# Gathers that begin when every direct load has landed

## What was changed

SyncE issues w1 and w2 right behind the identity, ahead of the dense values and the small constants, and waits for no gather. GpSimd waits for all four of these loads before its first gather. VectorE's waits for the dense values and the small constants move from its start to their first uses.

```diff
--- before.py
+++ after.py
@@ -256,12 +256,10 @@
         def _(sp):
             sp.dma_start(places_sb[:, :], places).then_inc(places_loaded, 16)
             sp.dma_start(ident[:, :], eye).then_inc(eye_loaded, 16)
+            sp.dma_start(w1_sb[:, :, :], w1).then_inc(w1_loaded, 16)
+            sp.dma_start(w2_sb[:, :, :], w2).then_inc(w2_loaded, 16)
             sp.dma_start(cap_dense[:, :], dense).then_inc(dense_loaded, 16)
             sp.dma_start(small_sb[:, :], small).then_inc(small_loaded, 16)
-
-            sp.wait_ge(gathered[1], 16 * UNIT)
-            sp.dma_start(w1_sb[:, :, :], w1).then_inc(w1_loaded, 16)
-            sp.dma_start(w2_sb[:, :, :], w2).then_inc(w2_loaded, 16)
             sp.wait_ge(y_ready, nbatch)
             sp.dma_start(out.rearrange("b w -> w b"), y_row[:, :]).then_inc(y_stored, 16)
             sp.wait_ge(y_stored, 16)
@@ -269,6 +267,11 @@
         @block.gpsimd
         def _(pool):
             pool.wait_ge(row_of_ready, 1)
+
+            pool.wait_ge(w1_loaded, 16)
+            pool.wait_ge(w2_loaded, 16)
+            pool.wait_ge(dense_loaded, 16)
+            pool.wait_ge(small_loaded, 16)
             for u, (first, n) in enumerate(units):
                 for g in range(first, first + n):
                     pool.indirect_dma_start(
@@ -492,6 +495,9 @@
 
                 dve.wait_ge(dots_act, rounds_upto(b))
                 dve.wait_ge(dots_dve, rounds_upto(b))
+                if b == 0:
+
+                    dve.wait_ge(dense_loaded, 16)
                 for h in range(NHALF):
                     i = slice(h * NFIELD // NHALF, (h + 1) * NFIELD // NHALF)
                     nc.vector.transpose(
@@ -522,6 +528,9 @@
             def take_layer1(b):
 
                 dve.wait_ge(layer1_done, b + 1)
+                if b == 0:
+
+                    dve.wait_ge(small_loaded, 16)
                 nc.vector.tensor_tensor(sum1[:, b, 0:outs1[b]], layer1_psum(b), small_parts[samples[b]][0],
                                         ALU.add).then_inc(sum1_ready, 1)
 
@@ -548,8 +557,6 @@
             for b, (first, n) in enumerate(batch):
                 if n < NROW:
                     nc.vector.memset(dots[b][:, n:, :], 0.0)
-            dve.wait_ge(dense_loaded, 16)
-            dve.wait_ge(small_loaded, 16)
             for stage, at in stages:
                 if stage == "rows":
                     take_rows_t(at)
```

## What the kernel has to compute

```python
e = jnp.stack([tbl_0[ids[:, 0]], ..., tbl_31[ids[:, 31]]], axis=1)   # [2048, 32, 256]
dots = jnp.einsum('bnd,bmd->bnm', e, e)
z = dots[:, iu, ju]                                                 # pairs i < j: 496
h = jnp.concatenate([z, dense_ctx], axis=1)                         # 512
h = jnp.maximum(h @ W_top1 + b_top1, 0.0)                           # 512
h = jnp.maximum(h @ W_top2 + b_top2, 0.0)                           # 256
y = h @ W_top3
```

## The kernel as it stood

| what | value |
|---|---|
| time, median of 3 runs (lowest to highest) | 157.22 us (157.1 to 157.23) |
| span of the profiled execution, slowest core (3) | 156.1 us |
| spans of cores 0, 1, 2 | 151.9, 155.3, 152.0 us |
| spans of cores 5, 6, 7 | 93.4, 94.7, 92.4 us |
| busy on core 3: PE, PEld, DVE, ACT, POOL | 64.3, 48.3, 33.2, 24.8, 60.8 us |
| core 3, first gather starts | 3.09 us |
| core 4, first VectorE copy from gp to dots (L488) | 19.54 us |
| core 3, chain that ended last: another core or an unknown queue | 51% of the span |

### Profiler output for the unedited kernel

One profiled execution on the slowest core, in us unless ns is written; L12 is line 12 of the kernel. 1 busy time (PEld: TensorE's weight loads), 2 busy tenths in 40 slices (PEclk: granted clock), 3 DMA queues, 4 the chain that ended last, 5 costly groups with the idle time before them and its releaser, 6 DMA issues.

```text
span 156.1 us, 2173 instructions; the slowest of 8 cores (92.4 to 156.1 us)
## 1 busy us (share of the span) xinstructions
PE 64.3 (41%) x920; PEld 48.3 (31%) x920; DVE 33.2 (21%) x98; ACT 24.8 (16%) x72; POOL 60.8 (39%) x68
## 2 busy tenths in 40 slices
PE   0070520000200100000000006988997999798974
PEld 0050410000100000000000004765875687567762
DVE  1010000000000000000001011274457344747461
ACT  3010000001000000000001002241454233433531
POOL 2777777777777777777750000000000000000000
PEclk9999999999999999999999999999999999999999
DMA  3859963333433343333430000000000000000000
GB/s 34 207 125 231 307 169 119 101 101 113 112 112 101 101 113 114 108 101 103 112 117 4 0 0 0 4 0 4 0 4 2 0 4 2 4 0 0 4 4 0
DMA packets 3948, 10.69 MB, mean 68 GB/s; under 512 B 1377, under 2 KB 1506, under 8 KB 3810
## 3 DMA queue, kind: packets, MB, share of 16 engines
q0 software_dynamic: 3072, 8.39, 19.2%
q1 hardware_dynamic: 866, 2.16, 5.5%
HBM read 10.54 MB, written 0.00 MB: 68 GB/s over the span
## 4 chain that ended last, share of the span: by engine, by line
another core or an unknown queue 51%; PE 27%; DVE 12%; issue 7%; DMA 1%; ACT 0%; DVEq 0%
PE gp L308 10%; PE xp L289 7%; DVE rows_t L481 4%; PE mlp L328 4%; DVE square L497 3%; DVE dots L488 3%; PE mlp L358 2%; DMA places_sb<-places 1%; PE mlp L340 1%; DVE feat L509 1%; PE gp L328 1%; PE mlp L347 0%; DVE feat_t L519 0%; PE mlp L368 0%
## 5 line engine op out<-in xcount | busy, mean ns | idle before, releaser
L274 POOL DMA_INDIRECT rows<-table,row_of x64 | 60.6, 948 | 19.6 <-issue 17.0
L308 PE MATMUL gp<-rows_t 128*64 128x64 f32 x512 | 26.7, 245 | 61.2 <-DVE rows_t L481 31.0
L308 PEld LDWEIGHTS gp<-rows_t 128*64 128x64 f32 x512 | 20.8, 152 | 68.9 <-issue 33.6
L289 PE MATMUL xp<-ident,rows 128*128 128x128 f32 x128 | 24.0, 316 | 25.3 <-issue 16.5
L488 DVE COPY dots<-gp 32x128 f32<-32x128 f32 (+2 forms) x34 | 9.7, 285 | 91.0 <-remote 73.0
L289 PEld LDWEIGHTS xp<-ident,rows 128*128 128x128 f32 x128 | 15.9, 158 | 29.6 <-issue 27.6
L424 ACT COPY rows_t<-xp 128x512 f32<-128x512 f32 (+1 forms) x17 | 9.7, 573 | 67.6 <-remote 39.3
L431 ACT COPY dots<-gp 32x128 f32<-32x128 f32 (+2 forms) x34 | 8.5, 249 | 53.3 <-remote 46.0
L481 DVE COPY rows_t<-xp 128x512 f32<-128x512 f32 (+1 forms) x16 | 10.8, 675 | 16.6 <-issue 7.7
L328 PE MATMUL mlp<-w_sb,feat_t 128*64 128x256 f32 (+1 forms) x80 | 6.9, 341 | 1.6 <-DVE feat_t L519 1.6
L497 DVE STREAM_TRANSPOSE square<-dots 128x256 f32<-128x256 f32 x10 | 5.6, 603 | 0.5
(11 more groups left out here) (33 smaller groups left out, 15.3 us busy)
## 6 DMA issues: line engine op xcount, KB each, us to landing
rows<-table,row_of POOLq DMA_INDIRECT x64
w_sb<-w SPq DMA_DIRECT2D x1, 1024.0 KB
w_sb<-w SPq DMA_DIRECT2D x1, 512.0 KB
small_sb<-small SPq DMA_DIRECT2D x1, 432.0 KB, 4.4
ident<-eye SPq DMA_DIRECT2D x1, 64.0 KB, 3.4
cap_dense<-dense SPq DMA_DIRECT2D x1, 40.5 KB, 3.4
places_sb<-places SPq DMA_DIRECT2D x1, 32.5 KB, 1.8
y<-y_row SPq DMA_DIRECT2D x1, 1.0 KB
```

The costliest lines, as they stand in the source:

```text
L274: pool.indirect_dma_start(out=rows[:, g, :], out_offset=None, in_=table[:, :], in_offset=bass.IndirectOffsetOnAxis(ap=row_of[:, g:g + 1].b ...
L289: done = nc.tensor.transpose(xp[u % NXP][:, h, c, :], rows[:, first + h, c * P:(c + 1) * P], ident[:, :])
L308: done = nc.tensor.matmul(gp[r % 2][q:q + PAIR, at:at + PAIR], x, x, start=(c == 0), stop=(c == NCHUNK - 1))
```

## On the chip

| kernel | median | lowest to highest |
|---|---|---|
| before | 157.22 us | 157.1 to 157.46 us, 4 runs |
| changed | 167.31 us | 166.88 to 167.57 us, 4 runs |

The account below looks back on a forecast made before the run. The prediction took a stall on one die, not any engine, as the bound. With the stall dissolved, core 4's 97.5 us plus about 8 us, and about 1 us above the span, gave 106 us, range 101 to 168.

Parts of the forecast that it names:

- the limit: Whole kernel: a stall on one die, not any engine; core 4 ends at 97.5 us, core 3 at 156.1 us.
- the less likely case: Stalled die: gathers alone keep the stall up, it only moves; 157.2 plus about 9, 166 us; slower given 0.35.
- The step that failed: Weight loads beside gathers on the DMA engines: their overlap starts the stall; without it all cores end like core 4, 106 us.
- its rival: Stalled die: gathers alone sustain the stall, which lasts 60 us beyond the weight loads; 166 us; slower given 0.35.
- The wait: GpSimd before its first gather: 2.16 MB of direct loads must land first, adding 7 to 10 us on every core.

## Review

### Why the prediction was wrong

The changed kernel is slower because GpSimd's gathers start 10.16 us later (13.25 against 3.09 us on the slowest cores), and the end of the stalled die hangs on the end of the gathers: it comes 74.9 us after the last one, as it came 75.4 us after it before. With the four waits of GpSimd taken out and the new order of the loads left in, the kernel took 157.77 us, beside 157.50 us for the kernel before.

The prediction read the limit rightly: one die stalls, the other ends at about 95 us, and what counts is whether the change dissolves the stall. It also named the way in which it came out: the gathers alone keep the stall up, it only moves, and the time is 166 us. Measured were 167.31 us. It held this for the less likely case, and its range of 101 to 168 us holds the measured time only because it spans both.

The step that failed is the cause of the stall. The prediction said that it begins where weight loads and gathers share the DMA engines, since both fell on the stretch from 10 to 20 us, and concluded that a burst which no longer meets the gathers leaves nothing to stall on. That was one coincidence in time. With no load of the weights at all the kernel took 157.89 us and stalled as before. The trace of the kernel before held a warning, which the prediction used for its rival alone: the rate was back at that of the gathers by 23 us, and the stall went on for 70 us more, through nothing but gathers.

What the stall looks like: on one die TensorE's signals reach ScalarE and VectorE late, by 66 us for the first four groups on core 3 of the kernel before, and TensorE itself is let on one instruction at a time. It takes the gathers: with as many bytes in direct loads of consecutive rows from SyncE, every core ran through and the kernel took 86.94 us. It doesn't take the other die: four cores alone took 156.93 us. It outlives the gathers: when TensorE began only after all of them had landed, one die ended at 147 to 150 us and the other was held until 91 to 95 us and ended at 152 to 158 us. Gathers spaced 1.44 instead of 1.21 us apart cut what trails them from 15.8 to 2.7 us, as a queue would. That it is a queue is inferred, and what it holds is not shown by any row. The spans of the executions come from records that the profiler takes while they run, and no run shows whether the stall is there without it. So the cause of the stall itself stays open beyond this: it goes with the gathers and not with the loads of the weights.

The Trainium skill, Perfetto Trace Analysis, section "Summary: the profiler window per engine type", says that a TensorE row ends at an estimate and that the passing on of its semaphore lies outside the row. The trace agrees: nothing on core 3 fills the time from the matmuls' end at 18.75 us to the start of both copies at 84.75 us, and the wait is put down to a releaser that the profile doesn't know. An end that is an estimate would also let the matmuls themselves be late; against that, TensorE started a matmul of a later group at 42.51 us, 42 us before those copies.

The Trainium skill, DMA: Bandwidth & Descriptors, section "SWDGE vs HWDGE vs iDMA", says that for DMAs issued from GpSimd its cores write the descriptors into rings in SBUF, and that hardware makes those for SyncE's. The fall from 157.5 to 86.94 us would go with that difference; the run changed the pattern of rows and the number of loads in flight too and can't tell these apart.

One size was off. The wait was put at 7 to 10 us and came to 10.16; 157.22 plus 10.16 is 167.38 us, beside the measured 167.31. The loads were costed at 307 GB/s, the fullest slice of the kernel before, in which gathers moved bytes as well; alone they reached 228 to 239 GB/s, and the last one landed 9.3 us after its issue.

### What to carry to other kernels

When one die's cores need half as long again as the other's for the same instructions, and waits end on a releaser that the profile can't name, look for the stage whose end the stall follows, and take away one suspect at a time before paying for a wait. Two things that begin in the same ten microseconds are one observation, not a cause. A wait ahead of a serial stage of 78 us moves everything behind it: its price is certain, while the gain rests on the theory.

### What the runs showed of the hardware

- GpSimd's gathers can hold up TensorE on a whole die. In the kernel before core 3's TensorE gets one matmul in 2.9 us between 42 and 54 us (2.65 us of wait and 0.26 us of work), with 101 to 117 GB/s moving into the core; SyncE's loads of consecutive rows at a mean of 126 GB/s do nothing of the kind.
- The two dies aren't alike in it. In every execution of the kernel before and of the experiments with gathers whose cores were recorded, the die of cores 0 to 3 stalled; in all four of the changed kernel it was the die of cores 4 to 7. Whether the kernel or the chip chooses the die wasn't tried.
- What the gathers leave behind needs no TensorE work at the time: with TensorE idle for the first 82 us, the cores of one die were still held for 8.2 to 14.7 us beyond their last gather.
